# Two-layer decoder kernel: where the expert scatter keeps its source rows, at which query tile the first attention pass begins its expert tiles, and the order of the router's last exp

**Trace summary.** How to read it: one execution, slowest core, us unless ns; L and a number is a source line. 1 busy time by engine, 2 the same in 40 slices (tenths; PEclk the granted TensorE clock), 3 DMA queues, 4 the chain that set the end, 5 groups by cost and what they waited for, 6 DMA issues and landing times. The chain is left out here.

```text
span 2085.7 us, 35305 instructions
## 1 busy us (share of the span) xinstructions
PE 1924.8 (92%) x12488; PEld 1694.8 (81%) x12488; DVE 1386.1 (66%) x3518; ACT 1033.7 (50%) x2094; POOL 772.2 (37%) x735
## 2 busy tenths in 40 slices
PE   6999999955599999999999999999999999998898
PEld 5768686734489988988998899889889988997787
DVE  6577777767557666756666666667567656756676
ACT  4353535332245555555554555555555555555444
POOL 1323232246712353143333323531433333236764
PEclk9999999976899999999999999999999999999999
DMA  7430403063232221141112114211121241111231
GB/s 279 182 132 1 132 1 121 1 207 127 101 94 67 63 78 44 55 145 55 44 55 75 50 48 125 84 44 57 55 64 44 72 139 44 55 44 39 58 112 46
DMA packets 126043, 168.88 MB, mean 81 GB/s; under 512 B 14880, under 2 KB 94512, under 8 KB 125616
## 3 DMA queue, kind: packets, MB, share of 16 engines
q1 hardware_dynamic: 112608, 132.92, 20.6%
q0 software_dynamic: 12448, 33.59, 4.8%
q10 hardware_dynamic: 816, 0.14, 0.1%
HBM read 101.58 MB, written 65.01 MB: 80 GB/s over the span
## 5 line engine op out<-in xcount | busy, mean ns | idle before, releaser
L2046 DVE TENSOR_TENSOR ptl<-score_banks,pth 128x512 fp32r<-128x512 f32 (+3 forms) x432 | 257.8, 621 | 233.0 <-ACT pth L1345 232.7
L1327 ACT ACTIVATE prob<-prob,negmax 128x128 f32<-128x128 f32 (+15 forms) x256 | 307.7, 1202 | 121.3 <-DVE prob L1991 120.6
L1011 PE MATMUL bank<-pth,vh 128*128 128x256 f32 x1088 | 314.8, 289 | 23.6 <-DVE ptl L2046 23.4
L1011 PE MATMUL bank<-ptl,vh 128*128 128x256 f32 x1088 | 308.0, 283 | 0.0
L1011 PE MATMUL bank<-pth,vl 128*128 128x256 f32 x1088 | 308.0, 283 | 0.0
L956 PE MATMUL score_banks<-kh,qh 128*128 128x512 f32 (+3 forms) x640 | 272.7, 426 | 17.9 <-DVE prob L1991 13.2
L1345 ACT ACTIVATE pth<-score_banks 128x512 fp32r<-128x512 f32 (+3 forms) x432 | 221.1, 544 | 127.9 <-PE score_banks L997 123.9
L1991 DVE TENSOR_SCALAR_CACHE_REDUCE prob<-score_banks,negmax 128x512 f32<-128x512 f32 (+3 forms) x384 | 248.9, 648 | 46.7 <-PE score_banks L958 13.2
L1548 POOL DMA_DIRECT2D scratch_slot_y<-ym x128 | 71.0, 555 | 551.8 <-ACT ym L1381 541.4
L2046 DVE TENSOR_TENSOR ptl<-bank,pth 128x512 fp32r<-128x512 f32 (+3 forms) x208 | 119.5, 574 | 187.9 <-ACT pth L1345 187.8
L956 PE MATMUL score_banks<-kl,qh 128*128 128x512 f32 (+3 forms) x640 | 236.6, 370 | 0.0
(11 more groups left out here) (405 smaller groups left out, 4247.0 us busy)
## 6 DMA issues: line engine op xcount, KB each, us to landing
w1T<-in_L_ffn_gate_up_proj SPq DMA_DIRECT2D x128, 192.0 KB, 2.5
scratch_slot_x<-zero SPq DMA_DIRECT2D x64, 256.0 KB, 2.2
xr<-scratch_slot_x SPq DMA_DIRECT2D x128, 128.0 KB, 3.1
scratch_slot_y<-ym POOLq DMA_DIRECT2D x128, 128.0 KB, 2.8
w2T<-in_L_ffn_down_proj SPq DMA_DIRECT2D x128, 96.0 KB, 2.6
scratch_khi<-khi SPq DMA_DIRECT2D x16, 256.0 KB, 2.8
scratch_klo<-klo SPq DMA_DIRECT2D x16, 256.0 KB, 2.5
scratch_vhi<-vhi SPq DMA_DIRECT2D x4, 1024.0 KB, 5.6
```

Source lines behind the costliest of these rows:

```text
L1011: last = nc.tensor.matmul(ps[OB][:, 0:HPP * P], v[:, b, :], pt[:, b].rearrange("p i q -> p (i q)"), start=(b == 0 and x == 0), stop=(b == ...
L1327: nc.scalar.activation(row, row, ACT.Exp, bias=negmax[:, w % 2:w % 2 + 1], scale=-1.0, accum_out=rowsum[:, t % 4, i:i + 1]).then_inc(p_rea ...
L2046: V.tensor_tensor(ptl[:, at, i, :], turn_bank(w, g)[:, 0:n * P].rearrange("p (b q) -> p b q", q=P), pth[:, at, i, :].bitcast(F32), ALU.sub ...
```

**Starting point.**

| | before |
|---|---|
| median of 3 runs | 2082.71 us (2082.52 to 2084.97) |
| profiled execution, its own time | 2087.54 us |
| its span in the trace | 2085.7 us |
| PE / DVE / ACT / POOL busy | 92% / 66% / 50% / 37% of the span |
| mean granted TensorE clock | 0.964 |

**Computes.**

```python
x = x + s * g                                  # end of layer 0
xn = _layernorm(x)
s = attention(xn, Wq, Wk, Wv, Wo)              # rope, causal softmax, 2048 x 2048 per head
router_probs = softmax(xn @ gate_weight.T)     # 64 experts
top_v, top_i = top_k(router_probs, 4); top_v /= top_v.sum(-1)
moe = sum over the 4 chosen experts: top_v * (silu(gate) * up) @ w2.T   # inner width 96
x = x + s * silu(moe)
```

**Change tried.** Four things. The buffers `rows4` (with the expert inputs that share its place) and `pth` swap places, which are equally large, and the scatter's source rows now lie in all of `rows4`'s place instead of half of `pth` and half of `ptl`. ScalarE's wait for the scatters at the ninth query tile (`t` = 8) of the first pass goes. `TILE_AT` has the first pass's expert tiles begin at `t` = 9 instead of `t` = 7; the two tiles that this takes out of it go to `t` = 14 of passes 1 and 2, one each. And the exp of the last block of router logits is issued ahead of the four roundings of the normalised input to `xn1h`, instead of behind them. GpSimd's own wait for the scatters at `t` = 8 and SyncE's before the first expert loads stay.

```diff
-        expert_in = ExitStack()
-        w1T = sb("w1T", [P, RAW, KD, 2, EI], F32, expert_in)
...
-        rows4 = s1b("rows4", [P, GATHERS, TOP, D])
-        assert GATHERS * TOP * D >= RAW * (KD * 2 * EI + D + D) + KD * P
+        pth = s1b("pth", [P, NT, HPP, P], F32R)
         wdiag = s1b("wdiag", [P, TOP, P])
...
-        pth, ptl = s1b("pth", [P, NT, HPP, P], F32R), s1b("ptl", [P, NT, HPP, P], F32R)
-
-        assert HPP * P == D and 2 * FEW == NT
-        xn1_rows = [part[:, FEW:].rearrange("p n i q -> p n (i q)").bitcast(F32) for part in (pth, ptl)]
+        expert_in = ExitStack()
+        w1T = sb("w1T", [P, RAW, KD, 2, EI], F32, expert_in)
+        w2T = sb("w2T", [EI, RAW, D], F32, expert_in)
+        xr = sb("xr", [P, RAW, D], F32, expert_in)
+        xT = sb("xT", [P, KD, P], F32, expert_in)
+        expert_in.close()
+
+        rows4 = s1b("rows4", [P, GATHERS, TOP, D])
...
+        xn1_rows = rows4[:].rearrange("p g k d -> p (g k) d")
+        ptl = s1b("ptl", [P, NT, HPP, P], F32R)
...
-        TILE_AT = [[0] * 7 + [1] * 2 + [2] * 7] + [[1] * 12 + [2] * 2 + [1] * 2 for _ in range(NAP - 2)] + [[1] * 4 + [0] * 12]
+        TILE_AT = [[0] * 9 + [2] * 7] + [[1] * 12 + [2] * (2 + (p < 3)) + [1] * (2 - (p < 3)) for p in range(1, NAP - 1)] + [[1] * 4 + [0] * 12]
...
-                sp.dma_start(xn1_rows[j], scratch["xn1"][some].rearrange("(c p) d -> p c d", p=P)).then_inc(xn1_kept, 16)
+                sp.dma_start(xn1_rows[:, j * FEW:(j + 1) * FEW, :], scratch["xn1"][some].rearrange("(c p) d -> p c d", p=P)).then_inc(xn1_kept, 16)
...
             act.wait_ge(rows_stored, 32 * NPASS)
+            route_exponents(NPASS - 1)
             for b in range(NPASS):
                 tok = slice(b * BLK, (b + 1) * BLK)
                 nc.scalar.activation(xn1h[:, :, tok], xn1T[:, :, tok], ACT.Copy).then_inc(xn1_hi, 1)
-            route_exponents(NPASS - 1)
...
-                    if kind == FIRST and t == FEW:
-
-                        act.wait_ge(scattered, 16 * NT * TOP)
                     if t == 0 and kind != FIRST:
...
-                        xn1_rows[n // FEW][:, n % FEW, :], None).then_inc(scattered, 16)
+                        xn1_rows[:, n, :], None).then_inc(scattered, 16)
```

More of the change, by code:

```diff
@@ L288, in build @@
         qh, ql = s1b("qh", [P, HPP, 2, BLK], F32R), s1b("ql", [P, HPP, 2, BLK], F32R)
-        pth, ptl = s1b("pth", [P, NT, HPP, P], F32R), s1b("ptl", [P, NT, HPP, P], F32R)
-        assert HPP * P == D and 2 * FEW == NT
-        xn1_rows = [part[:, FEW:].rearrange("p n i q -> p n (i q)").bitcast(F32) for part in (pth, ptl)]
+        expert_in = ExitStack()
[5 more added lines that the diff above has]
+        rows4 = s1b("rows4", [P, GATHERS, TOP, D])
+        assert GATHERS * TOP * D >= RAW * (KD * 2 * EI + D + D) + KD * P
+        assert GATHERS * TOP == NT and 2 * FEW == NT
+        xn1_rows = rows4[:].rearrange("p g k d -> p (g k) d")
+        ptl = s1b("ptl", [P, NT, HPP, P], F32R)
         mo = xn1T[:].rearrange("p k t -> p (k t)").rearrange("p (n d) -> p n d", d=D)
```

**Outcome.** The edit saved 0.9% of the run time.

| | before | after |
|---|---|---|
| median of 4 runs each | 2083.84 us (2082.52 to 2088.32) | 2066.19 us (2063.86 to 2067.36) |
| ratio | | 0.991, 95% interval 0.9892 to 0.9928 |
| profiled execution, its own time | 2087.54 us | 2063.86 us |
| its span in the trace | 2085.7 us | 2061.9 us |
| mean granted TensorE clock | 0.964 | 0.970 |

The kernel is 17.65 us faster by the medians. The spans of the two traced executions lie 23.8 us apart: that of before, 2087.54 us, is near the upper end of its kernel's times, and that of after, 2063.86 us, is the shortest of its four.

What follows compares the result with a forecast made beforehand. TensorE, busy 112.28 of 114 us behind the stall, was taken as the bound: query tile 9 starting 30 us earlier, less 3.6 us for moved expert tiles, gives 26; less 1.5 us for sharing VectorE; predicted 2058 us, range 2051 to 2067.

Steps and rivals of the forecast that it cites:

- query tiles 7 and 8: First pass, inside the old stall: without expert tiles and the lower clock, they take 19.5 us of TensorE instead of 26.1 us.
- 1.5 us taken off for a slowing that was not there: First pass: 1.5 us deducted from the gain for query tiles 7 and 8 sharing VectorE's time with GpSimd's scatters.
- the exp's 3.9 us: Router's last exp moved ahead of 3.90 us of roundings: attention and scatter both expected about 3.9 us earlier.
- The stall itself: TensorE's 20.26 us wait for expert tile 0's rows, end of query tile 6: shrinks to about 1 us.
- moved tiles: The two expert tiles moved to passes 1 and 2 cost 3.6 us there on a busy TensorE.
- The buffers' swap only makes this legal: The buffers' swap and ScalarE's dropped wait only make the later expert tiles legal; no gain of their own was counted.
- The strongest way to the other side: Stall only breaks into small waits, router chain collides with roundings, double expert tiles stall passes 1 and 2: near 2085 us.

**Why the prediction had the cause right and the gain too large.**

**The cause is the stall, and it was forecast.** In the kernel before, TensorE stood 20.26 us at the end of query tile 6 of the first pass for the rows of expert tile 0, which could be loaded only when all 64 scatters had landed. With the first expert tile two query tiles later TensorE does query tiles 7 and 8 in that time and asks for the rows at 575.41 us, 4 us after their load was issued. With nothing but the table of expert tiles put back, the wait was there again at 20.06 us and the kernel took 2087.19 us instead of 2062.81 us on the same chip. Without this part nothing of the gain is left; with it and the exp's move, but the scatter's source rows in their old place, the kernel took 2066.32 us, 17.0 us under the kernel before on that chip.

**The forecast** was 2058 us, 24.7 us under the 2082.71 us then known of the kernel before, with a range up to 2067 us. Measured were 2066.19 us, 17.65 us under the kernel before, and 20.5 us in a second timing. So the first time lies in the range by 0.8 us only, and partly by luck: of 5.0 us of gain that was counted and did not come (2.9 us for the exp, 2.1 us for query tiles 7 and 8), 2.8 us were offset by 1.5 us taken off for a slowing that was not there and by 1.3 us of smaller errors the other way. In the traces the gain at the start of query tile 9 is 26.4 us (601.81 to 575.41), in these pieces: 20.25 us of stall; 4.5 us since query tiles 7 and 8 take 21.6 us instead of 26.1 us; 1.0 us from the exp; 0.8 us by which layer 0 happened to end earlier in that execution (443.89 to 444.70, with no instruction changed; over all eight traces of these kernels it lies between 443.57 and 446.50); less 0.2 us between the first scatter and query tile 7. Then 3.1 us are given back where the two expert tiles went: query tiles 13 and 14 of passes 1 and 2 grow from 18.36 to 19.04 us and from 15.26 to 16.12 us. Without layer 0's share this leaves about 22.5 us as the change's own.

**Step that failed most: the exp's 3.9 us.** I took the length of the four roundings (3.90 us) as the gain of issuing the exp ahead of them. First, 0.9 us of the roundings had run beside VectorE's own two steps ahead of the exp, so VectorE's wait shrank by 2.9 us only. Secondly, moving VectorE's chain forward put it beside other instructions of GpSimd. GpSimd's part of the roundings (4.65 us) had run in VectorE's wait; it now starts 1.8 us later and VectorE's steps earlier, so the two meet. The same happens with GpSimd's rotations of the first queries. The last four products of two SBUF tensors took 4.63 us in the kernel before, behind the rotations, and 7.68 us now, beside the second of them; a step on 128x4 elements grew from 0.91 to 2.06 us. First the kernel before, then the changed one:

```profile
445.90 4.66 POOL L1500 TENSOR_TENSOR xn1l<-xn1T,xn1h 128x1024 fp32r<-128x1024 f32 x2 [6.79 <-ACT xn1h L1290]
453.52 0.91 DVE L1684 TENSOR_SCALAR last_work<-last_work 128x4 f32<-128x4 f32 x1
476.99 4.63 DVE L1961 TENSOR_TENSOR ohs<-oh,rank 128x1024 f32<-128x1024 f32 x4
```

```profile
447.67 4.65 POOL L1497 TENSOR_TENSOR xn1l<-xn1T,xn1h 128x1024 fp32r<-128x1024 f32 x2 [9.38 <-ACT xn1h L1291]
450.29 2.06 DVE L1681 TENSOR_SCALAR last_work<-last_work 128x4 f32<-128x4 f32 x1
472.08 7.68 DVE L1958 TENSOR_TENSOR ohs<-oh,rank 128x1024 f32<-128x1024 f32 x4
```

With the rotations moved behind the chain those four products took 4.63 us again and the chain of route steps (from the exp's arrival to the last cast) 30.1 us instead of 38.1 us. Beside the change's own collisions, other steps of the chain got shorter (the four additions of counts took 5.2 us before and 3.0 us now), so the chain grew by 1.9 us in all, from 36.2 to 38.1 us. Net, the exp's move is worth 1.0 us (with the exp alone put back behind the roundings, the first expert tile started 1.1 us later against layer 0's end). The Trainium skill, "SBUF — State Buffer", section "Who interferes with whom", states that a VectorE instruction with two SBUF inputs and a GpSimd instruction that reads SBUF exclude each other for a whole instruction, and that the order of issue decides who waits; the trace agrees in 4.63 against 7.68 us. GpSimd's cast of the first rotation grew as well (1.63 us instead of 0.61 us), beside other products of VectorE with two SBUF inputs.

**Step that was mis-sized: query tiles 7 and 8.** From the 26.1 us that these two query tiles took I took off 3 us for the lower clock behind the stall and 3.6 us for two expert tiles (1.8 us each, for which I had no row), which left 19.5 us; they took 21.6 us. The same two query tiles with their expert tiles take 24.2 us in pass 1 of the kernel before, with the same products and a granted clock of 1.00 (777.75 to 801.95 us), so the clock had cost 1.9 us, and the expert tiles 2.6 us. TensorE waits 1.1 and 1.8 us for VectorE in these query tiles without expert work, and 0.8 and 0.3 us at the same two places with it, so part of the expert work lay in those waits.

```profile
777.75 0.38 PE L1034 MATMUL bank<-pack,xr 128*128 128x128 f32 x2
...
801.95 0.40 PE L1034 MATMUL bank<-pack,xr 128*128 128x128 f32 x2
```

In passes 1 and 2 two expert tiles cost 3.1 us, where I had put 3.6 us. The 1.5 us that I took off for sharing VectorE's time with the scatters was not there: with half of the scatters left out, so that none ran beside them, those query tiles took 22.3 us, against 21.6 and 22.3 us with them. The granted clock behind the stall of the kernel before was 0.52, nearly throughout the level of 1.2 GHz (busy time of TensorE, its weight loads, VectorE, ScalarE and GpSimd, then the granted clock, the DMA share and GB/s):

```profile
576.00:582.00 6.00, 6.00 (x25) 5.39 (x24) 2.98 (x7) 2.13 (x5) 0.00 (x0) 0.52 0.76 217
```

TensorE had stood for 20.26 us before it. This agrees with what the Trainium skill, "TensorE: Matmul & The Clock Gate", section "What's actually happening", states: an idle TensorE is throttled to 1.2 GHz and activity releases it.

**The stall itself** shrank to nothing, where I had left 1 us of it, which is worth about that much.

**From 24.7 to 22.5 us** the list is: exp 2.9 us less, query tiles 7 and 8 0.6 us less (2.1 us longer, against the 1.5 us taken off), moved tiles 0.5 us more, stall 0.8 us more. From 22.5 us to the medians' 17.65 and 20.5 us no cause is shown. What the traces show is that executions of one kernel differ by such amounts: TensorE's granted clock falls at the start of a pass in one and stays at 1.00 in another (0.79 against 1.00 in the same 8 us of pass 2), 0 to 1.6 us a pass, and query tile 6 of the last pass took 16.0 us in the trace of before and 13.1 us in that of after, with the granted clock at 0.72 and 1.00. Eight us of it, before and after (engines as in the row above, then clock, DMA share and GB/s):

```profile
1930.00:1938.00 8.00, 5.26 (x19) 4.10 (x18) 4.98 (x10) 1.08 (x3) 7.09 (x6) 0.72 0.00 0
```

```profile
1909.00:1917.00 8.00, 5.20 (x32) 4.27 (x30) 5.41 (x11) 2.22 (x7) 7.28 (x6) 1.00 0.00 0
```

With layer 0's share, the starts of passes and query tiles 6 and 7 of the last pass taken off, both traces of the changed kernel are ahead of that of before by the same amount, 22.4 and 22.5 us. The traces give no sign that the change makes the drops at the starts of passes dearer: they cost 5.8 and 7.3 us with the old table, 7.8 and 5.1 us in the changed kernel. But the traced execution of before was 4.2 us longer than that kernel's median of 13, and no trace shows where a shorter one saves that.

**"The buffers' swap only makes this legal" was too little.** With the source rows left in the turned probabilities, the kernel is legal as well, ScalarE waiting 3.56 us for the last scatter at query tile 8; it took 2066.32 us against 2062.81 us (a difference that two timings of one kernel also show), and 4.9 us more to the first expert tile in the trace: 3.7 us of wait and 1.2 us at the lower clock behind it. So most of the gain is there without the new place, which adds 4.9 us by the trace.

**The strongest way to the other side,** by which the kernel would have stayed near 2085 us, did not happen: no wait for expert rows in passes 1 and 2, where three double expert tiles now follow each other, and no breaking of the stall into small waits beyond those of 1.1 and 1.8 us. One part of it did, the route chain's collision with GpSimd: the chain grew by 1.9 us.

**What to carry to other kernels.**

When an engine stands for a transfer that a long chain of small DMAs releases, first look whether its own program has work that can go ahead of the wait; here moving two expert tiles removed a wait of 20.26 us. Price such a move at both ends: work may lie partly in waits where it is taken out (two expert tiles were worth 2.6 us there) and cost more where the engine is busier (3.1 us). And a step brought forward by removing a wait lands beside other instructions; ask which, before the whole wait is counted as gain.

**What the runs showed of the hardware that was not expected.**

- GpSimd's issue of 32 indirect DMAs of 128 rows, 1.27 us each, left VectorE's and TensorE's work beside it as it was (query tiles of 13.73 us with and 13.73 us without; VectorE's products of two SBUF tensors 0.69 us both ways), while its elementwise instructions stretched VectorE's products by two thirds (4.63 to 7.68 us).
- The same instructions took 6.12 or up to 7.70 us at the start of a pass: 6.12 us in all 16 cases with a granted clock of 1.00, more in all 40 with one of about 0.8; and layer 0 ended anywhere in 443.6 to 446.5 us; differences under some 3 us between two single traces say nothing until they are counted from a common event.
